# Last feed-forward of a decoder: rows of the first six blocks picked by TensorE, the other rows scattered and loaded in seven transfers, and most sine products on GpSimd

## The chip, the cores and the metric

The kernel runs on one core of a Trainium2 chip. The metric is the device time in microseconds of one execution, the median of several runs. The trace is one profiled execution, with all times counted from the start of its span.

## What is computed

A decoder of four layers on x of 2 x 512 rows of 128 values. Each layer adds a self-attention, a cross-attention to 32 context rows and a feed-forward, each on the layer-normed rows. Only the last feed-forward is changed. It is a mixture of 16 experts, of which each row takes the best two:

```python
scores = jnp.einsum('btd,nd->btn', x, router_w) + router_bias
topv, topi = jax.lax.top_k(scores, 2)
weights = jax.nn.softmax(topv, axis=-1)
mag = jnp.einsum('td,ndh->tnh', fx, bank_mag)        # h = 256
freq = jnp.einsum('td,ndh->tnh', fx, bank_freq)
hidden = jnp.tanh(mag) * jnp.cos(softplus(freq) + 0.1 + bank_phase[None, :, :])
out_all = jnp.einsum('tnh,nhd->tnd', hidden, bank_down)
out = weighted sum of the two chosen experts' rows
out = out * rsqrt(mean(out * out) + 1e-6) * norm_w     # added to x
```

## The kernel before, in words

Every layer part is a block of code per engine, and a barrier of all engines stands between parts. The last one, `routed_experts` (from L2023), works as follows. All tiles are 128 rows, all values float32 unless told otherwise.

**Routing.** TensorE norms' transposes and the router give scores of 1024 rows for 16 experts. `choose` (VectorE) finds the two best and marks them. `count_ranks` (TensorE) counts for each row how many earlier rows chose the same expert. `give_slots` (VectorE) turns this into a slot for each of the 2048 (row, choice) pairs: blocks of 128 slots, block j < 16 holds expert j's first 128 rows, blocks 16 to 30 are further blocks, whose expert (`name_owners`) depends on the data. It also makes `rank_hot` and `block_hot`, GpSimd multiplies (`mark_origins`), TensorE sums the two into a table (`place`), and `point` (VectorE) reads from it which row each slot takes (`source_at`) and to which place its answer goes (`target_at`). SyncE has meanwhile stored the normed rows in device memory (L2434).

**Blocks.** GpSimd's `take` issues for each of 31 blocks an indirect DMA that gathers 128 rows into `block_x` (L2151), all of them ahead of any other work of its queue; then `give_back` issues for each block, after `y_copied`, an indirect DMA that scatters its answers (L2158).

**Steps.** The blocks are worked in nine steps of 2, 4, 4, 4, 4, 4, 4, 3 and 2. For a step s of four blocks:

- TensorE: `block_T` transposes the rows (bank 6), `freq` and `mag` multiply them with the up weights (banks 0 to 3 by turns, banks 4 and 5), `down` multiplies the hidden values with the down weights (bank 7). Each float32 matmul of 128 columns is two instructions in the trace. Its order in iteration s is freq(s+1), block_T(s+2), mag(s+1), down(s-1).
- VectorE: `sizes` (absolute value, L2261), `softplus` (L2268), `turns` (phase L2274, u L2280, `whole` L2282, fraction L2284), `times_sine` (L2290), `copy_y` (L2295). Its order in iteration s is softplus(s), turns(s), sizes(s+1), copy_y(s-2), times_sine(s-1).
- ScalarE: Exp and Ln for the softplus (L2235, L2237), Tanh (L2244), Sin (L2251), with two table loads a step, and the copy of the transposed rows (L2228). Its order in iteration s is Exp and Ln of s, Tanh of s, Sin of s-1, copy_xT(s+2); copy_xT(0) and copy_xT(1) stand ahead of the loop.
- SyncE: loads of the up weights (256 KB a block) and down weights (129 KB a block). There are two slots of four blocks for up weights and three for down weights. `load_up(s)` waits for mag of s-2, `load_down(s)` for down of s-3; the queue's order is load_up(s), load_down(s), load_up(s+1).

**End.** SyncE waits for all scatters, loads the answers into `y2` in four transfers, ScalarE and VectorE weigh and add the two shares, square, take means, and GpSimd raises to the power -1/2 (L2495); then the residual is added and stored in two halves.

`keep_busy(core, pe, n)` issues n matmuls of 256 columns (two instructions each) whose result nobody reads; six stand ahead of each layer norm's transposes.

## Time and profile before

| | |
|---|---|
| Median of three runs | 1006.78 us (1006.16 to 1008.92) |
| Profiled execution | 1009.46 us |
| Its span, first to last instruction | 1007.7 us |
| Start of the last feed-forward | 862.3 us |
| Busy in the span: TensorE / VectorE / ScalarE / GpSimd | 76 / 57 / 44 / 37 % |
| Indirect DMAs issued by GpSimd | 31 gathers, 31 scatters |
| Weight blocks streamed in the last feed-forward | 31 x (256 + 129) KB |

The busy shares are averages over the whole decoder; what the change can do is read from the last 145 us. The chain of waits (the work that ended last, followed back from the last instruction) reaches back exactly to the barrier at 862.3 us. PE is TensorE's matmuls, PEld its weight loads, DVE VectorE, ACT ScalarE, POOL GpSimd, SPq the DMA queue of SyncE. The granted clock of TensorE is given as a share of 2.4 GHz: 1.00 is 2.4 GHz, 0.50 is 1.2.

### The profile page before, as it was taken

The page shows a single profiled execution, that of the slowest core. Times are in us where ns is not written, and L with a number is a line of the kernel's source. Part 1 is how long each engine was busy: PE and PEld are TensorE (multiplying, and loading weights), DVE is VectorE, ACT ScalarE, POOL GpSimd, SP SyncE. Part 2 cuts the span into 40 slices and gives each one's busy share as a digit, 9 for nine tenths or more (in the row PEclk, how much of TensorE's full clock was granted, in tenths as well). Part 3 has the DMA queues.
Part 4 walks back from the last instruction along what each step waited for, and adds up shares of the span by engine and source line. Part 5 has one row for each costly group of instructions (what it writes and reads, how often), then busy time and mean ns, then how long its engine had stood idle before and what let it go on. Part 6 is the DMA issues. An engine that isn't in the chain of part 4 may idle for free. (4 is left out here: it accounts for less than half of the span.)

```text
span 1007.7 us, 14790 instructions
## 1 busy us (share of the span) xinstructions
PE 769.3 (76%) x5228; PEld 463.0 (46%) x5228; DVE 578.3 (57%) x1424; ACT 444.8 (44%) x671; POOL 368.0 (37%) x742
## 2 busy tenths in 40 slices
PE   4799777799568878999988888765779977457760
PEld 2545364644332245667762222352444544347660
DVE  6978336510584167211158988378688837637772
ACT  3277613231147733322232877524237743137751
POOL 5467336200355531000042232120347633278572
PEclk9699978899788998999995999975769999757885
DMA  8330000000014001111001300000014000437632
GB/s 292 108 98 31 2 1 0 1 1 0 1 32 127 32 1 43 32 43 42 10 17 48 108 19 1 1 1 1 17 48 121 7 2 0 137 81 153 186 100 78
DMA packets 33630, 50.83 MB, mean 50 GB/s; under 512 B 4181, under 2 KB 22869, under 8 KB 33305
## 3 DMA queue, kind: packets, MB, share of 16 engines
q1 hardware_dynamic: 31576, 45.87, 14.8%
q0 software_dynamic: 1984, 4.07, 2.1%
q8 instruction: 39, 0.64, 0.3%
q14 instruction: 31, 0.25, 0.1%
HBM read 37.41 MB, written 12.52 MB: 50 GB/s over the span
## 5 line engine op out<-in xcount | busy, mean ns | idle before, releaser
L744 ACT ACTIVATE l_attn_probs<-psum 128x1024 f32<-128x1024 f32 (+3 forms) x256 | 189.9, 789 | 66.7 <-PE psum L685 66.0
L845 DVE TENSOR_REDUCE l_attn_maxes<-psum 128x1 f32<-128x512 f32 (+2 forms) x320 | 183.4, 630 | 36.6 <-PE psum L665 22.6
L702 PE MATMUL psum<-l_attn_probs,l_attn_v_now 128*32 128x512 f32 (+3 forms) x1024 | 110.4, 504 | 12.1 <-POOL l_attn_probs L566 9.0
L661 PE MATMUL psum<-heads_kT,heads_qT 64*128 64x512 bf16 (+3 forms) x384 | 103.5, 357 | 20.3 <-DVE l_attn_maxes L845 14.6
L138 POOL TENSOR_TENSOR rstd<-var_eps,minus_half 128x4 f32<-128x4 f32 x24 | 24.7, 1027 | 248.6 <-DVE var_eps L124 248.6
L566 POOL TENSOR_SCALAR_AFFINE_SELECT l_attn_probs<-l_attn_probs 128x256 f32<-128x256 f32 x192 | 79.9, 424 | 80.6 <-ACT l_attn_probs L744 78.3
L145 PE MATMUL psum<-constants 128*128 128x256 f32 x184 | 60.6, 496 | 32.5 <-PEq L1560 11.6
L685 PE MATMUL psum<-l_attn_q2T,heads_kT 64*128 64x512 bf16 (+3 forms) x384 | 68.8, 345 | 8.5 <-ACT l_attn_q2T L798 4.2
L163 ACT COPY x_normed_T<-psum 128x512 f32<-128x512 f32 x24 | 13.7, 587 | 117.8 <-PE psum L153 117.7
L145 PEld LDWEIGHTS psum<-constants 128*128 128x128 f32 x184 | 45.6, 257 | 43.3 <-issue 34.4
L1757 ACT ACTIVATE l_ffn_hT<-psum 128x1024 f32<-128x1024 f32 x32 | 32.7, 1023 | 67.8 <-PE psum L1735 67.8
L1765 DVE SCALAR_TENSOR_TENSOR l_ffn_acc<-psum,l_ffn_gates,l_ffn_acc 128x128 f32<-128x128 f32 x64 | 18.0, 344 | 77.3 <-PE psum L1748 77.3
L1735 PE MATMUL psum<-x_normed_T,l_ffn_w 128*128 128x512 f32 x128 | 59.0, 617 | 0.9 <-DVE l_ffn_probs L1821 0.9
L1748 PEld LDWEIGHTS psum<-l_ffn_w,l_ffn_hT 128*128 128x128 f32 x512 | 58.2, 192 | 2.9 <-issue 2.9
L1748 PE MATMUL psum<-l_ffn_w,l_ffn_hT 128*128 128x128 f32 x512 | 58.4, 275 | 0.0
L685 PEld LDWEIGHTS psum<-l_attn_q2T,heads_kT 64*128 64x128 bf16 x384 | 19.3, 94 | 77.0 <-ACT l_attn_probs L744 39.8
L661 PEld LDWEIGHTS psum<-heads_kT,heads_qT 64*128 64x128 bf16 x384 | 31.4, 97 | 48.8 <-DVE l_attn_maxes L845 39.7
L665 PEld LDWEIGHTS psum<-ident_halves_bf,mask_halves_bf 64*128 64x128 bf16 x512 | 39.6, 101 | 18.0 <-issue 5.0
L665 PE MATMUL psum<-ident_halves_bf,mask_halves_bf 64*128 64x64 bf16 x512 | 46.2, 199 | 0.0
L2174 PE MATMUL psum<-l_ffn_xT,l_ffn_w_up 128*128 128x128 f32 x248 | 41.0, 334 | 6.3 <-DMA l_ffn_w_up<-in_l_up 4.3
L2158 POOL DMA_INDIRECT l_ffn_answers<-l_ffn_block_x,l_ffn_target_at x31 | 38.4, 1237 | 19.9 <-DVE l_ffn_block_x L2295 12.0
L2174 PEld LDWEIGHTS psum<-l_ffn_xT,l_ffn_w_up 128*128 128x128 f32 x248 | 38.8, 246 | 8.3 <-issue 4.7
(341 smaller groups left out, 1462.9 us busy)
## 6 DMA issues: line engine op xcount, KB each, us to landing
l_ffn_w_up<-in_l_up SPq DMA_DIRECT2D x31, 256.0 KB
l_attn_stacks<-l_attn_split SPq DMA_DIRECT2D x24, 192.0 KB, 2.9
heads_qT<-l_attn_stacks SPq DMA_DIRECT2D x24, 192.0 KB
heads_kT<-l_attn_stacks SPq DMA_DIRECT2D x24, 192.0 KB
l_ffn_w<-in_l_w SPq DMA_DIRECT2D x16, 256.0 KB, 3.0
l_ffn_w_down<-in_l_down SPq DMA_DIRECT2D x31, 129.0 KB, 2.9
l_attn_stacks<-l_attn_split SPq DMA_DIRECT2D x24, 128.0 KB, 2.6
constants<-in_consts SPq DMA_DIRECT2D x1, 1686.0 KB, 6.7
```

What stands on the lines that cost most here:

```text
L145: pe.matmul(core.bank[7][:, 0:BANK // 2], core.ident, core.const["mask_halves"], start=True, stop=True)
L566: pool.affine_select(at, at, [[0, 2], [1, P]], ALU.is_ge, 0.0, base=0, channel_multiplier=-1)\
L661: last = pe.matmul(out, heads_of(qT, g, h // 2, half)[:, qt * P:(qt + 1) * P], heads_of(kT, g, h // 2, half)[:, 0:width], start=True, stop ...
L665: last = pe.matmul(out[:, at:at + STACK], core.mask_halves[rows_of(half), part, :], core.ident_halves[rows_of(half), :], start=False, stop ...
L685: last = pe.matmul(core.bank[2 + 2 * (u % 2) + half][:, 0:SEQ - q_from], heads_of(kT, g, pair, half)[:, kt * P:(kt + 1) * P], queries[:, q ...
L702: last = pe.matmul(core.bank[6][32 * h:32 * h + 32, q_from:SEQ], v_now[g % 2][:, kt, h, :], probs[(g * TPB + kt) % 3][:, h, q_from:SEQ], s ...
L744: act.activation(probs[(g * TPB + kt) % 3][:, 2 * pair:2 * pair + 2, q_from:SEQ], core.psum[:, b0:b0 + 2, 0:SEQ - q_from], ACT.Square if S ...
L845: dve.tensor_reduce(maxes[g % 2][:, qt, heads[0]:heads[-1] + 1:2], ring_bank(item)[:, 0:len(heads) * width].rearrange("p (h w) -> p h w", ...
L1735: last = pe.matmul(core.bank[2 + 2 * (c % 2) + b], w1[p][:, c * P:(c + 1) * P], core.xnT[:, b * SEQ:(b + 1) * SEQ], start=True, stop=True)
L1748: last = pe.matmul(core.bank[6 + b][:, t * P:(t + 1) * P], hT[p][:, c, at:at + P], w2[p][:, c * D:(c + 1) * D], start=c == 0, stop=c == C - 1)
L2158: pool.indirect_dma_start(answers, bass.IndirectOffsetOnAxis(ap=target_at[:, j:j + 1], axis=0), block_x[:, j, :], None).then_inc(spread_ou ...
L2174: last = pe.matmul(products(bank)[:, chunk(i, c)], w_up[:, up_at(s) + i, at:at + P], xT[s % 2][:, i * P:(i + 1) * P], start=True, stop=True)
```

## The change

- **Rows of blocks 0 to 5** (steps 0 and 1) are no longer gathered. VectorE makes for each of these blocks a one-hot matrix, `hots`, of 8 x 128 columns (`pick_rows`), and TensorE multiplies the eight tiles of normed rows with it (`pick`); what comes out is already transposed.
- **Rows of blocks 6 to 30**: GpSimd scatters the normed rows to their slots in device memory, `core.slots`, in 16 indirect DMAs as soon as the slots are known (`scatter`). SyncE waits for all of them and loads the blocks of steps 2 to 8 in seven transfers (`take`). `core.slots` is filled with zeros in the first layer by one transfer from a new constant.
- So `rank_hot`, `mark_origins`, `place` and `point` serve only the way back. They move: `sort` behind the picks, `mark_origins` behind the scatters, `place` behind mag(2), `point` and `make_gates` behind times_sine(0). `down(0)` waits for `targets`, as `place` now uses bank 7.
- **Up weights** get a third slot, and SyncE's order becomes load_up(s), load_down(s-1).
- **times_sine** of steps 2 to 8 goes to GpSimd, whose order becomes times_sine(s), give_back(s-1). `copy_y(s-2)` moves to between softplus(s) and turns(s). copy_xT(1) moves behind Ln of step 0.
- Two more `keep_busy`, of 8 and 16 matmuls, stand around `count_ranks`.
- At the end, the squares and mean squares of batch 0 come ahead of the shares of batch 1. `y2` and the one-hot matrices share memory with the `angle` and `hidden` tiles.

```diff
-    STEP, UPS, DOWNS, ANGLES, TAKEN = 4, 8, 12, 3, 2
+    STEP, UPS, DOWNS, ANGLES, PICKED, HOTS = 4, 12, 12, 3, 2, 3
...
         def load_up(sp, s, experts_at):
-            if s >= 2:
-                sp.wait_ge(m_ps.handle, m_ps.at(s - 1))
+            if s >= UPS // STEP:
+                sp.wait_ge(m_ps.handle, m_ps.at(s - UPS // STEP + 1))
...
-        def take(pool, s):
...
+        def scatter(pool):
+
+            pool.wait_ge(core.consts_loaded, 32)
+            pool.wait_ge(core.sig("ln_xn").handle, core.sig("ln_xn").at(TILES))
+            pool.wait_ge(slots_known.handle, slots_known.at(1))
+            for n in range(PAIRS):
+                pool.indirect_dma_start(core.slots, bass.IndirectOffsetOnAxis(ap=slot_at[:, n:n + 1], axis=0),
+                                        core.xn[:, n % TILES, :], None).then_inc(scattered.handle, 16)
+
+        def take(sp, s):
+            first, n = blocks_of[s][0], len(blocks_of[s])
+            sp.dma_start(block_x[:, first:first + n, :],
+                         core.slots[first * P:(first + n) * P, :].rearrange("(b p) d -> p b d", p=P))\
+              .then_inc(taken[s - PICKED], 16)
...
+        def pick(pe, s):
+
+            if s >= 1:
+                pe.wait_ge(xT_ready.handle, xT_ready.at(s))
+            for i, j in enumerate(blocks_of[s]):
+                pe.wait_ge(hot_done.handle, hot_done.at(j + 1))
+                for t in range(TILES):
+                    last = pe.matmul(core.bank[6][:, i * P:(i + 1) * P], core.xn[:, t, :], hots[j % HOTS][:, t, :],
+                                     start=t == 0, stop=t == TILES - 1)
+                last.then_inc(picked_ps.handle, 1)
...
         def down(pe, s):
             if s >= 1:
                 pe.wait_ge(y_copied.handle, y_copied.at(s))
+            else:
+                pe.wait_ge(targets.handle, targets.at(1))
...
+            dve.tensor_copy(slot_at[:, :], slot[:, :]).then_inc(slots_known.handle, 1)
+            dve.scalar_tensor_tensor(key[:, :, :], ranks, 1.0, marks[:, 0:TILES, :], ALU.add, ALU.mult)\
+               .then_inc(keyed.handle, 1)
+            dve.wait_ge(keyed.handle, keyed.at(1))
+
+        def pick_rows(dve, blocks):
+
+            for j in blocks:
+                if j >= HOTS:
+                    dve.wait_ge(picked_ps.handle, picked_ps.at(j - HOTS + 1))
+                dve.scalar_tensor_tensor(hots[j % HOTS], spread(key[:, :, j], 2, P), -1.0,
+                                         spread(w[:, L3F["ramp"]], 1, TILES), ALU.add, ALU.is_equal)\
+                   .then_inc(hot_done.handle, 1)
...
             @block_.sync
...
+                load_down(sp, 1, fixed(1))
+                load_up(sp, 2, fixed(2))
+                load_down(sp, 2, fixed(2))
+                sp.wait_ge(scattered.handle, scattered.at(16 * PAIRS))
+                for s in range(PICKED, STEPS):
+                    take(sp, s)
...
+                for s in range(3, STEPS + 1):
...
+                        load_up(sp, s, experts_at[s])
+                    if s > 3:
+                        load_down(sp, s - 1, experts_at[s - 1])
...
             @block_.tensor
...
+                keep_busy(core, pe, 8, bank=2)
                 count_ranks(pe)
-                place(pe)
-                block_T(pe, 0)
+                keep_busy(core, pe, 16, bank=2)
+                pick(pe, 0)
                 freq(pe, 0)
-                pe.wait_ge(targets.handle, targets.at(1))
                 mag(pe, 0)
-                block_T(pe, 1)
+                pick(pe, 1)
...
+                    if s == 1:
+                        place(pe)
...
             @block_.gpsimd
...
+                scatter(pool)
                 mark_origins(pool)
...
                 for s in range(STEPS):
-                    give_back(pool, s)
+                    if s >= 2:
+                        times_sine(pool, s)
+                    if s >= 1:
+                        give_back(pool, s - 1)
+                give_back(pool, STEPS - 1)
...
             @block_.vector
...
                 give_slots(dve, link)
-                point(dve, link)
+                pick_rows(dve, range(HOTS + 1))
+                sizes(dve, 0)
+                pick_rows(dve, range(HOTS + 1, FIRST))
                 name_owners(dve, link)
-                make_gates(dve, link)
-                sizes(dve, 0)
+                sort(dve, link)
                 for s in range(STEPS):
                     softplus(dve, s)
+                    if s >= 2:
+                        copy_y(dve, s - 2)
                     turns(dve, link, s)
                     if s + 1 < STEPS:
                         sizes(dve, s + 1)
-                    if s >= 2:
-                        copy_y(dve, s - 2)
-                    if s >= 1:
+                    if s == 1 or s == 2:
                         times_sine(dve, s - 1)
+                    if s == 1:
+                        point(dve, link)
+                        make_gates(dve, link)
                 copy_y(dve, STEPS - 2)
-                times_sine(dve, STEPS - 1)
...
         def load_rest(sp):
...
+            sp.wait_ge(core.consts_loaded, 16)
+            sp.dma_start(core.slots.rearrange("(b p) d -> p b d", p=P), spread(core.const["zeros"], 1, L3_BLOCKS))\
+              .then_inc(core.consts_loaded, 16)
```

## Rows read from the trace of the kernel before

**Rows 1.** Busy time, granted clock and transfers in four stretches (columns in the first line)
```profile
core 0: us, PE busy (x) PEld busy (x) DVE busy (x) ACT busy (x) POOL busy (x), PEclk, DMA share, GB/s
862.00:870.00 8.00, 6.76 (x36) 5.14 (x36) 5.41 (x30) 1.17 (x2) 2.30 (x4) 1.00 0.81 256
874.00:883.00 9.00, 0.74 (x13) 0.67 (x12) 7.13 (x17) 0.00 (x0) 3.37 (x3) 0.50 0.03 9
922.00:932.00 10.00, 7.01 (x37) 6.72 (x37) 7.00 (x9) 5.55 (x6) 7.82 (x8) 0.67 0.97 159
```

**Rows 2.** Timeline of the routing: start us, length us, engine, line, operation, count
```profile
862.36 2.83 PE L145 MATMUL psum<-constants 128*128 128x256 f32 x12 [0.65 <-PEq L1405]
...
877.79 0.42 DVE L2338 TENSOR_REDUCE l_ffn_slot<-l_ffn_picked 128x16 f32<-128x256 f32 x1
...
885.34 0.18 DVE L2376 TENSOR_SCALAR l_ffn_source_at<-l_ffn_second 128x31 uint32<-128x31 f32 x1
...
886.40 1.23 POOL L2151 DMA_INDIRECT l_ffn_block_x<-l_ffn_rows,l_ffn_source_at  x1 [2.59 <-DVE l_ffn_source_at L2376]
...
892.42 3.79 PE L2174 MATMUL psum<-l_ffn_xT,l_ffn_w_up 128*128 128x128 f32 x16 [0.46 <-ACT l_ffn_xT L2228]
```

**Rows 3.** Chain of waits around step 1: start us, length us, what
```profile
897.93 6.05 DMA l_ffn_block_x<-l_ffn_rows,l_ffn_source_at
...
904.03 0.68 PE psum L2167 x4
...
906.62 1.06 ACT l_ffn_angle L2235
...
914.65 1.06 ACT l_ffn_angle L2235
```

**Rows 4.** Timeline of later steps, ScalarE and TensorE
```profile
919.02 1.05 ACT L2251 ACTIVATE l_ffn_sine<-l_ffn_angle 128x1024 f32<-128x1024 f32 x1
...
940.13 3.75 PE L2174 MATMUL psum<-l_ffn_xT,l_ffn_w_up 128*128 128x128 f32 x16 [3.46 <-DMA l_ffn_w_up<-in_l_up]
...
946.67 1.06 ACT L2235 ACTIVATE l_ffn_angle<-l_ffn_angle 128x1024 f32<-128x1024 f32 x1
...
969.84 0.63 ACT L2235 ACTIVATE l_ffn_angle<-l_ffn_angle 128x512 f32<-128x512 f32 x1
```

**Rows 5.** Chain of waits at the end, then DMA issues (KB each, us to landing)
```profile
972.69 1.23 POOL l_ffn_answers L2158
...
987.54 2.25 DMA l_ffn_answers<-l_ffn_block_x,l_ffn_target_at
...
l_ffn_y<-l_ffn_answers SPq DMA_DIRECT2D x4, 256.0 KB, 3.7
```

**Rows 6.** GpSimd's groups by form: count, busy us, mean ns, idle before
```profile
L1446 POOL TENSOR_TENSOR l_xattn_probs<-l_xattn_probs,l_xattn_inv 128x512 f32<-128x512 f32 x16 | 16.8, 1053 | 16.3 <-DVE l_xattn_inv L1374 16.3
...
L1435 POOL TENSOR_TENSOR x_resid<-x_resid,w_l_xattn 128x1024 f32<-128x1024 f32 x4 | 9.4, 2349 | 4.9 <-DVE x_normed L129 4.9
...
L394 POOL TENSOR_TENSOR l_attn_probs<-l_attn_qk 128x1024 f32<-128x1024 f32 x1 | 2.0, 1982 | 6.0 <-ACT l_attn_v L763 6.0
```

**Rows 7.** Layer 1: timeline of GpSimd, then VectorE's groups by form
```profile
279.47 2.79 POOL L441 TENSOR_TENSOR l_attn_probs<-l_attn_qk,l_attn_tables 128x1024 f32<-128x1024 f32 x1 [5.12 <-ACT l_attn_probs L751]
...
L396 DVE TENSOR_TENSOR l_attn_probs<-l_attn_probs 128x256 f32<-128x256 f32 x1 | 2.5, 2458 | 0.0
...
L396 DVE TENSOR_TENSOR l_attn_scratch<-l_attn_scratch 128x256 f32<-128x256 f32 x1 | 0.4, 425 | 0.0
```

**Rows 8.** Timeline of a fraction on VectorE and a gather issued in it
```profile
912.13 1.23 DVE L2284 TENSOR_TENSOR l_ffn_angle<-l_ffn_angle,l_ffn_whole 128x1024 f32<-128x1024 f32 x1
912.52 1.65 POOL L2151 DMA_INDIRECT l_ffn_block_x<-l_ffn_rows,l_ffn_source_at  x1 [0.30 <-issue]
```

**Rows 9.** First layer: a stretch as in rows 1, and SyncE's timeline
```profile
25.00:30.00 5.00, 3.20 (x10) 2.75 (x11) 4.62 (x19) 0.58 (x1) 2.86 (x10) 0.50 0.61 239
...
38.90 1.65 SPq L352 DMA_DIRECT2D heads_qT<-l_attn_stacks  x2
```

71 lines of the change are left out of this document (30 added, 41 removed).

## The prediction

> **What bounds the kernel now.** I read four views in this order: the chain of waits, the timeline of the last feed-forward, the table of stretches, and the groups by line. The chain begins at 862.31 us, where the last feed-forward starts behind a barrier of all engines, and runs to the end of the span at 1007.7. So everything ahead is untouched but for one new transfer near the start, and the change is decided inside 145 us. That stage has three parts.
>
> *Routing.* Row norm, router, choice and slots take until 878.2; then the hot matrices, `mark_origins`, `place` and `point` give the source indices at 885.5, and GpSimd issues its first gather at 886.40 [rows 2]. Gathers follow each other every 1.25 us. The last one of step 2, issued at 897.93, lands only at 904.0, because it runs beside the 1 MB of `load_up(2)`. That landing releases `block_T(2)`, then the copy of xT(2), and, since ScalarE works in order, the Exp of step 1 at 906.62 [rows 3]. I call the start of step s's Exp t(s).
>
> *Steps.* From t(1) = 906.62 to t(2) = 914.65 it is 8.03 us [rows 3], a closed ring of Exp, Ln, softplus, phase, u, `whole`, fraction and the next step's size. `copy_y` (0.68) and `times_sine` (1.21) stand between a size and the next softplus, while ScalarE computes Exp and Ln (2.15 us), and so cost nothing. Later periods are longer: freq(5) waits for its up weights until 940.13, t(5) is 946.67, and t(8) is 969.84 [rows 4]. The seven periods sum to 63.2 us; six full ones at 8.03 and a short one of 6.2 would be 54.4. Late weights, and TensorE behind them at the lower clock, cost about 9 us.
>
> *Tail.* GpSimd is behind with the scatters: it issues twelve from 972.69 on, 1.27 us apart, the last at 987.54, and that one lands 2.25 us later at 989.79 [rows 5]. Loading, norm and store take the remaining 17.9 us.
>
> **Routing after the change.** Slots are known at 878.2, and the copy into `slot_at` adds 0.2. From the source indices to the first gather it was 0.9 us (885.5 to 886.40 [rows 2]), so the first of 16 scatters goes at 879.3. The first takes 0.3 more than the spacing of 1.27 [rows 5], so the last is issued at 879.3 + 0.3 + 15 x 1.27 = 898.7 and lands 2.25 to 2.9 later: 901.3. SyncE waits for all 16, then issues the seven loads of `take`, each read in 512-byte rows; the first is 256 KB. The nearest row is the 256 KB loads of `y2` in the tail, 3.7 us in the median with four in flight [rows 5]; the first of a queue is a little quicker, and I take 3.3 behind 0.2 of SyncE's own: `block_T(2)` at 904.8, against 904.03 now. Bounds: 903 (as quick as the scatter's 2.25) to 907.5 (the 6.05 of a gather beside 1 MB of weights [rows 3]). From there transposes, copy and table load take 2.6, as now: **t(1) = 907.4**, 0.8 later.
>
> TensorE's new path fits below this. `keep_busy` of 8, in 16 instructions of 2.83 / 12 = 0.236 us [rows 2], ends at 869.4 + 3.8 = 873.2, before the marks; the 16 after the ranks fill 874.6 to 882.2. Each picked block is 16 instructions of 128 columns, 2.0 us at full clock (half of the 3.79 that 16 took at 892.42 with the clock at its lower level [rows 1, 2]). Blocks 0 and 1 end at 886.2 (their hot matrices, 1.22 each on VectorE, are there at 880.0 and 881.2), freq(0) and mag(0) at 888.6, the four blocks of step 1 at 896.6, freq(1) at 899. Behind the picks VectorE has `name_owners` 1.2 and `sort` 4.0, to 897.2, then softplus and turns of step 0 (2.5) and sizes(1), to 901.1. All this is done ahead of 904.8. So the start of freq(0) some 5.8 us before 892.42 is worth nothing: the 16 scatters end last. `keep_busy` and `place` (1.2 us in step 1) cost nothing under that cover; without it they would cost their 2 and 1 us. `mark_origins`, moved behind the scatters on GpSimd, is through by 904.5, and `place` needs it at 914.
>
> **Steps after the change.** (1) The third slot of up weights, and `load_up` ahead of `load_down` in SyncE's queue, end the waits of freq(4) and freq(5): load_up(5) needs only m_ps(2) and y_ps(0), some 10 us before freq(5) wants it. SyncE stands in line behind `load_down`'s wait for y_ps(s-3), as before; that comes over 8 us ahead of `turns(s)`. Cost zero; with that cover gone the old stalls of 3 to 4 us each return. (2) `copy_y` moves between softplus and phase, where nothing covers it: +0.7 in each step from s = 2, so the ring is 8.73. (3) In step 1 `times_sine(0)`, `point` and `make_gates` (0.69 + 1.1 + 0.63) are slightly more than Exp and Ln, and copy_y(0) waits for `down(0)`, which waits for `targets`: 0.3 each, less the narrow copy. With t(2) = 907.4 + 8.05 = 915.45 this gives t(3) = 924.4.
>
> (4) `times_sine` of steps 2 to 8 goes to GpSimd. A 1024-wide product of two SBUF operands takes 1.98 or 2.35 us there [rows 6]; on VectorE it was 1.21 in covered time. What decides is what it does to VectorE. In layer 1 such a product was handed to GpSimd at 279.47, in the middle of a VectorE product; the next VectorE product, 256 wide, then took 2.46 us, where the same size elsewhere takes 0.43 [rows 7]. GpSimd's own 2.79 is 0.6 of waiting and about 2.15 of work. So these instructions exclude each other for their whole length, and GpSimd won the 0.03 us gap between two instructions of VectorE. In a steady step the sine of s-1 ends 5.42 us after t(s) (919.02 + 1.05 - 914.65 [rows 3, 4]). VectorE, with `copy_y` in front, is then between u and `whole`, and the fraction still lies ahead. GpSimd gets in at the next gap, and VectorE waits about 2.1 us. The ring becomes 8.73 + 2.1 = **10.83**. Bounds for this cost: 0 (no exclusion here) to 2.35; I take 2.1 since rows 7 are the same pairing.
>
> The Trainium skill, SBUF — State Buffer, "SBUF: two separate sides", says that the pair of SBUF ports shared by the two engines is an exclusive lock, also against a one-source VectorE instruction in a two-port mode, which `whole` would be. Rows 7 bear out the first half, for two-source products. Were `whole` free of it, the product would start beside it and the fraction would lose only 1.4, 0.7 less in each step; no row read here separates the two.
>
> From t(3) on: t(4) = 935.2, t(5) 946.1, t(6) 956.9, t(7) 967.8; step 7 has three blocks and step 8 two, 6.9 + 2.1: t(8) = 976.8, against 969.84. Then come Exp, Ln, softplus, copy_y and turns of 512 columns; sin(7) ends at 980.9, its product (768 wide, 1.6) at 982.6.
>
> GpSimd's queue is now product(s), scatters(s-1). In the steps it keeps up: 2.1 and four scatters of 1.27, or 6.4 for the four where VectorE's products cross them (0.95 becomes 1.65 [rows 8]), are below 10.8. At the end it doesn't: behind product(7) four scatters (to 988.0), product(8), 512 wide (1.05, to 989.2), three scatters (to 993.2), then two, the last issued at 994.8 and landed at **997.0**, against 989.79: +7.2. `down(8)` and its copy, at 991.8, hide beside them.
>
> Tail: squares of batch 0 move ahead of the shares of batch 1. The two mean_sq come in the same order behind about the same VectorE work; I take +0.2, bounds -0.5 and +0.7.
>
> Zero fill of `core.slots`: 31 x 64 KB = 2.03 MB, some 6 us. The first loads end near 28 us (0.61 of the engines' time in 25 to 30), the fill near 34; the first `lay_out` starts at 38.90 [rows 9]. Taken as 0, bounds 0 and +3.
>
> Sum: 1007.7 + 7.2 + 0.2 = 1015.1 for the span, +7.4. The profiled execution took 1009.46, 1.8 above its span and 2.7 above the median of the three runs, 1006.78; 7.4 on that median is **1014.2 us**.
>
> **The rivals.** (A) *The products don't meet*: the sine comes after the fraction has begun, or GpSimd doesn't exclude VectorE. Ring 8.73, t(8) = 966.2; product(7) waits for scatters until 971.8, and GpSimd's queue ends with an issue at 985.8, landed 988.0: -1.8 + 0.2, 1005.2 us. For it: the sine would have to be only 0.9 us later. Against: rows 7. It decides below a hold of 0.4 us a step. (B) *Half met*, `whole` not excluded: 5 x 0.7 less, 1010.7. (C) *Quick scatters on top of (A)*: t(1) at 905, 1002.6. Against: sizes(1) can't come before 901. (D) *TensorE at the lower clock in the picks*: now it has 0.50 in 874 to 883 [rows 1]; six blocks at 3.79 take 22.7 us, xT(1) comes at 909, sizes(1) at 914, t(1) 7 us later: 1021. Against: it had 1.00 while it was busy in 862 to 870, and the new work leaves it few gaps. (E) *The change doesn't do what it says*: up weights stay late since the transfers are full (0.97 in 922 to 932 [rows 1]), one stall of 3.5 a step at its worst; two of them fit the 2.1 us holds, leaving +3, 1017. Against: half of what filled them then were gathers.
>
> **How the numbers follow.** Forecast 0.54 (own range 1010.5 to 1018.5: holds of 1.9 to 2.35 over six steps, `block_T(2)` from 903 to 907.5), A 0.18, B 0.10, C 0.07, D 0.06, E 0.05. The range, 1003.5 to 1019.0, takes in A, B and E and leaves out C and D. Less than 0.3% (1003.8 to 1009.8) can hardly be told from no change. Faster: C and a part of A, 0.12; same: the rest of A and the low end of B, 0.22; slower 0.66.
>
> **What would show it.** Right: fractions (L2284 now) or `whole` of 2.8 to 3.3 us in place of 1.23 and 0.69, periods near 10.8 from t(3), no wait of freq(4) and freq(5) for a transfer, `block_T(2)` near 905. Wrong: fractions of 1.23 us (A); 3.8 us a picked block (D); `turns` waiting for down weights; pair 1 of the first attention waiting for its heads.

## The result, and the profile after

The changed kernel takes 1014.29 us, the median of five runs (1013.62 to 1017.12). The kernel before took 1006.78 beside it (five runs, 1002.97 to 1008.92). The ratio is 1.008, with a 95% interval of 1.0058 to 1.0101: 7.5 us slower, which is small but clear of the noise. The forecast was 1014.2.

The profiled execution of the changed kernel took 1014.13 us with a span of 1012.2, against 1009.46 and 1007.7. Those spans differ by only 4.5, because the last feed-forward began 2.5 us earlier in this profile. That start wanders: over the changed kernel and the experiments it lay between 857.5 and 861.6, in no order that follows the edits. So times of the stage are counted below from its own start, the first row-norm statistics on VectorE: 862.35 before (the barrier's end, as the matmuls of [rows 2]) and 859.82 after. From there to the end of the span it was 145.4 us and is now 152.4: +7.0 in the stage itself.

The page of the changed kernel, its first two parts (busy time of each engine; granted clock in tenths over 40 slices):

```profile
span 1012.2 us, 15062 instructions
PE 783.7 (77%) x5366; PEld 475.1 (47%) x5366; DVE 587.1 (58%) x1422; ACT 445.0 (44%) x671; POOL 363.8 (36%) x734
...
PEclk9599979799778998999995999975869999979865
```

The shares hardly moved, though 7 us were lost. They are means over the whole decoder and say nothing here. The table of stretches (columns as in [rows 1]) shows what changed:

```profile
874.00:883.00 9.00, 8.54 (x56) 7.79 (x55) 6.40 (x10) 0.59 (x2) 5.25 (x4) 1.00 0.07 24
883.00:892.00 9.00, 9.00 (x80) 8.82 (x80) 6.92 (x13) 2.33 (x3) 7.47 (x6) 1.00 0.13 44
892.00:902.00 10.00, 2.07 (x17) 1.86 (x16) 4.23 (x7) 2.47 (x3) 8.15 (x11) 0.87 0.14 48
902.00:912.00 10.00, 7.44 (x41) 7.20 (x42) 2.50 (x3) 6.51 (x7) 0.10 (x1) 0.61 1.02 308
922.00:932.00 10.00, 7.56 (x66) 7.21 (x64) 8.78 (x9) 8.89 (x9) 4.02 (x2) 1.00 0.57 176
```

TensorE has the full clock in the picks (1.00 where [rows 1] had 0.50), and all its work there is done by 894.8. Then it stands for 9.5 us: about 6.0 of GpSimd's 8.15 us in 892 to 902 are the scatters that everything waits for, the rest is `mark_origins` behind them. In 922 to 932 the transfers take 0.57 instead of 0.97, and TensorE's clock is 1.00 instead of 0.67. So the two parts of the change that concern TensorE and the weights do what they say. (The clock is not higher everywhere: in 942 to 952 it is 0.74, where it was 0.80 before.)

**Routing.** The timeline of the changed kernel, GpSimd, VectorE, SyncE's queue, TensorE and ScalarE (L2375 is a hot matrix, L2389 `rank_hot`; start us, length us, engine, line, operation, count, idle before and its releaser):

```profile
876.53 1.63 POOL L2157 DMA_INDIRECT l_ffn_slots<-x_normed,l_ffn_slot_at  x1 [12.96 <-DVE l_ffn_slot_at L2365]
878.13 1.22 DVE L2375 SCALAR_TENSOR_TENSOR l_ffn_hidden<-l_ffn_key,w_l_ffn 128x1024 f32<-128x1024 f32 x1
878.46 1.72 POOL L2157 DMA_INDIRECT l_ffn_slots<-x_normed,l_ffn_slot_at  x1 [0.30 <-issue]
...
884.27 0.96 POOL L2157 DMA_INDIRECT l_ffn_slots<-x_normed,l_ffn_slot_at  x1 [0.30 <-issue]
884.62 1.21 DVE L2375 SCALAR_TENSOR_TENSOR l_ffn_angle<-l_ffn_key,w_l_ffn 128x1024 f32<-128x1024 f32 x1
...
890.16 2.35 DVE L2389 TENSOR_TENSOR l_ffn_rank_hot<-l_ffn_rank,w_l_ffn 128x1024 bf16<-128x1024 f32 x2
890.32 1.89 POOL L2157 DMA_INDIRECT l_ffn_slots<-x_normed,l_ffn_slot_at  x1 [0.30 <-issue]
...
898.85 0.96 POOL L2157 DMA_INDIRECT l_ffn_slots<-x_normed,l_ffn_slot_at  x1 [0.30 <-issue]
901.08 4.34 SPq L2162 DMA_DIRECT2D l_ffn_block_x<-l_ffn_slots  x7
904.25 1.12 PE L2188 MATMUL psum<-constants,l_ffn_block_x 128*128 128x128 f32 x4 [9.50 <-DMA l_ffn_block_x<-l_ffn_slots]
...
907.29 1.06 ACT L2261 ACTIVATE l_ffn_angle<-l_ffn_angle 128x1024 f32<-128x1024 f32 x1
```

The chain is the forecast one: sixteen scatters, SyncE, the first load, `block_T(2)`, the Exp of step 1. But from the first issue to the last it is 22.3 us; fifteen steps of 1.27 and the 0.3 of the first would be 19.3. Five issues took 1.63, 1.72, 1.13, 1.78 and 1.89 in place of 0.96 (1.27 for the first). Each of them began while VectorE was inside an instruction that reads two SBUF operands: four in hot matrices, one in `rank_hot`. What counts is the order. The issue at 878.46 began 0.33 into a hot matrix that still had 0.89 to go, and took 0.76 longer. The one at 884.27 began 0.35 ahead of a hot matrix and took its usual 0.96, and so did the one at 880.49, 0.12 ahead of another. So an issue that comes second waits out what is left of VectorE's instruction, all but about 0.13 us. t(1) comes 47.5 us after the stage's start, against 44.3 before [rows 3]: 3.2 later, where 0.8 was forecast.

**Steps.** One turn of the steady state, from the timeline of the changed kernel (L2277 is the sine, L2308 `whole`, L2316 `times_sine`, L2310 the fraction, L2287 the next sizes, L2220 `down`):

```profile
938.05 0.68 DVE L2321 COPY l_ffn_block_x<-psum 128x512 f32<-128x512 f32 x1
...
939.11 1.05 ACT L2277 ACTIVATE l_ffn_sine<-l_ffn_angle 128x1024 f32<-128x1024 f32 x1
...
940.11 0.69 DVE L2308 TENSOR_SCALAR l_ffn_whole<-l_ffn_angle 128x1024 f32<-128x1024 f32 x1
940.24 2.76 POOL L2316 TENSOR_TENSOR l_ffn_hidden<-l_ffn_hidden,l_ffn_sine 128x1024 f32<-128x1024 f32 x1 [2.13 <-ACT l_ffn_sine L2277]
...
940.83 3.25 DVE L2310 TENSOR_TENSOR l_ffn_angle<-l_ffn_angle,l_ffn_whole 128x1024 f32<-128x1024 f32 x1
...
943.14 3.75 PE L2220 MATMUL psum<-l_ffn_w_down,l_ffn_hidden 128*128 128x128 f32 x16 [1.14 <-POOL l_ffn_hidden L2316]
...
944.11 1.22 DVE L2287 TENSOR_SCALAR l_ffn_angle<-psum 128x1024 int32<-128x1024 int32 x1
945.37 1.06 ACT L2261 ACTIVATE l_ffn_angle<-l_ffn_angle 128x1024 f32<-128x1024 f32 x1 [3.44 <-DVE l_ffn_angle L2287]
```

The sine ends at 940.16, 0.05 after `whole` began. GpSimd's product is listed from 940.24 on and ends at 943.00, 2.20 us after `whole` did. It takes 2.76, where experiment 2 shows 2.34 for it with no such instruction beside it. Then it goes ahead of the fraction, which is listed as running 3.25 us where its work is 1.23 [rows 8]. When it ends, sizes and Exp follow without a gap: the 2.03 us are on the ring. Five fractions are like this, those of steps 3 to 7 (four of 3.25 and a 768-wide one of 3.02 in place of 0.96). `whole` keeps its 0.69 each time.

The starts of Exp, counted from the stage's start, are 44.3, 52.3, 60.3, 71.9, 84.3, 92.5, 101.4, 107.5 before for steps 1 to 8, and 47.5, 55.5, 64.3, 74.9, 85.5, 96.2, 106.6, 115.3 after. Before, two periods of 11.58 and 12.43 with late weights stand among ones near 8. After, those from step 3 on are 10.65, 10.64, 10.64 and 10.38, and 8.77 for the narrower step 7, with no wait of `freq(4)` or `freq(5)` for a transfer. The wait of 3.46 us [rows 4] is gone, and a smaller loss in every step has taken its place.

**End.** The chain of waits of the changed kernel, its last part:

```profile
971.25 2.33 POOL l_ffn_hidden L2316
...
973.75 1.53 POOL l_ffn_answers L2169
...
979.43 1.99 POOL l_ffn_hidden L2316
...
986.39 1.27 POOL l_ffn_hidden L2316
...
992.94 2.26 DMA l_ffn_answers<-l_ffn_block_x,l_ffn_target_at
995.21 0.39 SPq L2491
```

GpSimd's queue of products and scatters runs without a gap from 971.25, the product of step 6, on; the forecast had it full from the product of step 7. Its last scatter begins 133.1 us after the stage's start in place of 125.2 (987.54 [rows 5] less 862.35): +7.9. From SyncE's load of the answers to the end it is 17.0 us instead of 17.9. All of this 0.9 lies in the final store: up to it both kernels take 13.1, so the new order of the tail gained nothing.

### The profile page after: what moved, and what is told of

The parts are those of the page before. It is cut to its first block and busy times, and to the rows that moved or that the text cites. A ratio compares the mean times of both kernels' runs of the same rounds, so it can differ in the third digit from the quotient of the medians.

```text
span 1012.2 us, 15062 instructions
## 1 busy us (share of the span) xinstructions
PE 783.7 (77%) x5366; PEld 475.1 (47%) x5366; DVE 587.1 (58%) x1422; ACT 445.0 (44%) x671; POOL 363.8 (36%) x734
## 5 line engine op out<-in xcount | busy, mean ns | idle before, releaser
L145 PE MATMUL psum<-constants 128*128 128x256 f32 x232 | 71.2, 472 | 32.4 <-PEq L1560 11.6
L145 PEld LDWEIGHTS psum<-constants 128*128 128x128 f32 x232 | 54.5, 243 | 44.1 <-issue 34.2
L2169 POOL DMA_INDIRECT l_ffn_answers<-l_ffn_block_x,l_ffn_target_at x31 | 35.3, 1138 | 26.3 <-DVE l_ffn_block_x L2321 18.1
L2195 PE MATMUL psum<-l_ffn_xT,l_ffn_w_up 128*128 128x128 f32 x248 | 35.7, 305 | 9.2 <-ACT l_ffn_hidden L2270 8.0
L798 ACT COPY l_attn_q2T<-psum 128x1024 bf16<-128x1024 bf16 x24 | 24.3, 1011 | 38.8 <-PE psum L611 38.8
```

The costliest lines, as they stand in the source:

```text
L145: pe.matmul(core.bank[bank][:, 0:BANK // 2], core.ident, core.const["mask_halves"], start=True, stop=True)
L2169: pool.indirect_dma_start(answers, bass.IndirectOffsetOnAxis(ap=target_at[:, j:j + 1], axis=0), block_x[:, j, :], None).then_inc(spread_ou ...
L2195: last = pe.matmul(products(bank)[:, chunk(i, c)], w_up[:, up_at(s) + i, at:at + P], xT[s % 2][:, i * P:(i + 1) * P], start=True, stop=True)
```

## The experiments

Each experiment was measured beside the kernel before on its own chip, where that took 1005.74 to 1006.75 us. So experiments are best compared by their ratios; differences of medians can be off by up to 1 us. "Last scatter" is the start of the last scatter of answers, counted from the stage's start: 125.2 before, 133.1 after.

**1. Products back on VectorE.**

```diff
-                    if s >= 2:
-                        times_sine(pool, s)
...
-                    if s == 1 or s == 2:
+                    if s >= 1:
                         times_sine(dve, s - 1)
```

> The changed kernel with one part undone: all sine products on VectorE again, behind the next step's size. Theory (exclusion): in the changed kernel the fraction took 3.25 us in five full steps and 3.02 in step 7 instead of 1.23 and 0.96, 2.03 lost in each of six. Without the GpSimd product the fractions take 1.23, the ring goes from 10.64 to about 8.7, t(8) comes 12 us earlier counted from t(3) less the last one, and GpSimd has only scatters, so the last scatter is issued 13 to 14 us earlier: about 1000.6 us. Rival (the product costs only its own length in GpSimd's queue): only the tail shrinks, by product(7) and product(8), 2.0 + 1.3 us: about 1011.

Measured: 1008.76 us against 1005.74, ratio 1.0022 (1.0001 to 1.0043), so 5.5 better than the change (5.8 by the ratios). All full-width fractions are back at 1.23: the product on GpSimd was what they waited for. But the periods are 8.61, 10.11, 10.16, 9.94 and 8.93, not 8.73. The timeline of this kernel, TensorE, VectorE and ScalarE, and the granted clock of that stretch (columns as in [rows 1]):

```profile
932.87 3.51 PE L2220 MATMUL psum<-l_ffn_w_down,l_ffn_hidden 128*128 128x128 f32 x16 [2.59 <-DVE l_ffn_hidden L2316]
...
936.42 0.69 DVE L2321 COPY l_ffn_block_x<-psum 128x512 f32<-128x512 f32 x1 [1.39 <-PE psum L2220]
936.48 1.02 ACT L2270 ACTIVATE l_ffn_hidden<-psum 128x1024 f32<-128x1024 f32 x1 [1.41 <-PE psum L2220]
...
932.00:942.00 10.00, 7.52 (x52) 7.36 (x52) 7.39 (x9) 7.13 (x8) 5.39 (x5) 0.83 0.60 192
```

A wait that was not forecast stands under the first. `down` comes after 2.6 us in which TensorE had nothing to do, and takes 3.5 us where it takes 2.02 at the full clock. `copy_y` waits 1.39 for it, and in its new place, ahead of the phase, that wait is on the ring. In its old place, behind the next sizes, it was beside Exp and Ln.

**2. The product waits for the next fraction.**

```diff
                     if s >= 2:
+                        if s + 1 < STEPS:
+                            pool.wait_ge(frac_done.handle, frac_done.at(s + 2))
                         times_sine(pool, s)
```

> The changed kernel with one wait added: GpSimd starts the sine product of a step only when VectorE has finished the fraction of the next step. The product stays on GpSimd and starts about 1 us later at the least. Theory (exclusion by timing): the product now falls beside the size and the softplus, which read PSUM; the fractions take 1.23 us, the ring falls to about 8.7, t(8) comes 9 to 10 us earlier, the last scatter about 10: 1004.5 us. Rival (GpSimd is simply slow, its product late for down): a later product makes each step longer still or leaves it, 1014 to 1020 us.

Measured: 1014.46 (1.0088, 1.0071 to 1.0105), no better than the change; the rival holds. Fractions are at 1.23 again, yet the periods are 10.0, 9.88, 9.54, 8.38 and 9.24. The timeline, GpSimd, TensorE and VectorE:

```profile
932.51 2.34 POOL L2316 TENSOR_TENSOR l_ffn_hidden<-l_ffn_hidden,l_ffn_sine 128x1024 f32<-128x1024 f32 x1 [9.26 <-DVE l_ffn_angle L2310]
...
934.99 3.24 PE L2220 MATMUL psum<-l_ffn_w_down,l_ffn_hidden 128*128 128x128 f32 x16 [2.38 <-POOL l_ffn_hidden L2316]
...
938.27 0.69 DVE L2321 COPY l_ffn_block_x<-psum 128x512 f32<-128x512 f32 x1 [1.16 <-PE psum L2220]
```

The product of 2.34 us, twice VectorE's, is now late itself; `down` follows it, mostly at the lower clock (2.0 to 3.6 us), and `copy_y` waits for `down`. The loss has only moved. Part of this profile's loss is another: its first scatter of rows went 19.0 us after the stage's start, not 16.7. TensorE's clock fell to 0.50 in 866 to 870, and the ranks stood behind the first new `keep_busy`, which took 6.6 us.

**3. copy_y back behind the sizes, products left on GpSimd.**

```diff
-                    if s >= 2:
-                        copy_y(dve, s - 2)
                     turns(dve, link, s)
                     if s + 1 < STEPS:
                         sizes(dve, s + 1)
+                    if s >= 2:
+                        copy_y(dve, s - 2)
```

> The changed kernel with one other part undone: copy_y stands behind the next step's size again, so u, whole and the fraction of a step start 0.7 us earlier; the products stay on GpSimd. Theory: in the changed kernel the product is handed to GpSimd at t + 5.52 while whole runs from t + 5.38 to 6.07; 0.7 us earlier the fraction has begun at t + 5.40, so the product is handed over 0.1 us after it, must wait for it, and VectorE loses nothing: ring 8.0 as long as GpSimd keeps up. Product (1.1 of waiting + 2.1) and four scatters (5.8) make 9.0 of GpSimd, more than 8.0, so GpSimd falls behind and later products slip into u or whole again in some steps; I expect a ring between 8.0 and 9.5 and 999 to 1007 us. Rival (the GpSimd product costs 2 us a step wherever it falls): only the 0.7 of copy_y goes, ring 9.9, 1009.5 us.

Measured: 1006.70 against 1005.74 (1.0011, 0.9994 to 1.0029), 7.6 better than the change and inside the range given. Fractions 1.23, periods 8.35, 8.02, 8.02, 8.36, 9.01. The timeline, VectorE and GpSimd:

```profile
929.26 1.22 DVE L2310 TENSOR_TENSOR l_ffn_angle<-l_ffn_angle,l_ffn_whole 128x1024 f32<-128x1024 f32 x1
929.27 3.42 POOL L2316 TENSOR_TENSOR l_ffn_hidden<-l_ffn_hidden,l_ffn_sine 128x1024 f32<-128x1024 f32 x1 [2.20 <-ACT l_ffn_sine L2277]
```

Without the 0.7 us of `copy_y` ahead of it, the fraction starts 0.01 us before GpSimd's product, and now it is the product that waits: 3.42 instead of 2.34. It ends 2.21 after the fraction, as it ended 2.20 after `whole` in the changed kernel. Its delay is hidden. Only in this one step do the two meet; in the next four GpSimd is still at its scatters, and its products begin some 0.85 us after the fraction is over. So the hold on VectorE is a matter of who comes first, and `copy_y` decided it.

**4. Both back.** Edits 1 and 3 together.

> The changed kernel with both of these undone: products on VectorE, copy_y behind the size. What is left of the change is the picking, scattering, loading, the third slot of up weights and the order of the tail. Theory: ring 8.03 in all full steps, 0.7 us a step below the kernel with only the products moved back, over six steps 4 us: about 996.5 us, 10 below the kernel before, of which 9 are the weight stalls that the third slot removes. Rival (copy_y in front of the phase is free, since ScalarE or TensorE sets the period): no difference between the two, 1000.6 us.

Measured: 1003.55 (0.9971, 0.9952 to 0.9991). The expected 996.5 was 7 us too low. `down` still takes 3.63 and 3.43 us in two steps and gives periods of 9.66 and 8.92 (Tanh waits 2.12 for the first), 2.5 us together. Another 3.1 is t(1), at 47.4 instead of 44.3, which the expectation left out. But it is 10.7 better than the change, and 2.2 better than the kernel before: what remains of the change is worth having.

**5. Without keep_busy.**

```diff
-                keep_busy(core, pe, 8, bank=2)
                 count_ranks(pe)
-                keep_busy(core, pe, 16, bank=2)
```

> The changed kernel without its two new keep_busy of 8 and 16 matmuls around the ranks. Theory: they hold the clock (1.00 from 862 to 892 in the changed kernel) for picks that have slack: in the changed kernel freq(1) is done 10 us before block_T(2) comes, so even with the first picks at the lower clock t(1) stays where the scatters put it: 1014 us, no difference. Rival (D of the prediction): all six picks at 3.8 us, xT(1) some 11 us later, t(1) later by 1 to 5 us: 1016 to 1019 us.

Measured: 1015.93 against 1006.51 (1.0109, 1.0081 to 1.0137), 1.6 above the change by the medians (2.9 by the ratios); the intervals overlap. In the trace the first scatter goes 17.45 after the stage's start instead of 16.71 and the last one 40.94 instead of 39.03, and t(1) is at 49.4 instead of 47.5. In 874 to 883 the clock is 0.57, not 1.00. The picks have slack, but the ranks, which lead to the slots, don't; and one more scatter issue is lengthened (six, by 4.2 us in all, instead of five by 3.0).

**6. Two slots of up weights, SyncE's old order.**

```diff
-    STEP, UPS, DOWNS, ANGLES, PICKED, HOTS = 4, 12, 12, 3, 2, 3
+    STEP, UPS, DOWNS, ANGLES, PICKED, HOTS = 4, 8, 12, 3, 2, 3
...
+                    load_up(sp, s, experts_at[s])
+                    load_down(sp, s, experts_at[s])
```

> The changed kernel with two slots of up weights again and load_up(s), load_down(s) in SyncE's queue as before. Theory (the exclusion covers it): with a ring of 10.64 us load_up(5) is issued near 931.5 and lands near 939, freq(5) is done by 942 and its size is wanted at 944, so no step gets longer: 1014.5 us. Rival (the third slot is worth its 3 to 9 us by itself, as the sum of the prediction took it off the kernel before): the waits of freq(4) and freq(5) return and the kernel takes 1017 to 1022 us.

Measured: 1017.14 (1.0110, 1.0081 to 1.0138). The stage took 152.7 us to the end of the span, 0.3 more than with three slots, and its periods are the same but for one of 11.23. Yet the wait for the weights of step 5 is back:

```profile
940.00 2.02 PE L2195 MATMUL psum<-l_ffn_xT,l_ffn_w_up 128*128 128x128 f32 x16 [3.57 <-DMA l_ffn_w_up<-in_l_up]
```

The period it falls in is 10.65 all the same: the held fraction covers it. So the third slot did end this wait, and in this kernel the wait costs nothing. The median is 2.9 above the change's, which the trace doesn't explain; the intervals overlap.

**7. Step 1 no longer waits for the rows of step 2.** On top of 4: `block_T(2)` behind mag(1), copy_xT(2) behind Ln of step 1.

```diff
                 for s in range(STEPS):
-                    if s + 2 < STEPS:
+                    if 1 <= s and s + 2 < STEPS:
                         block_T(pe, s + 2)
...
+                    if s == 0:
+                        block_T(pe, 2)
```

> The kernel with products on VectorE and copy_y back, and in addition the rows of step 2 asked for later: ScalarE copies xT(2) behind Ln of step 1, not ahead of its Exp, and TensorE transposes them behind mag(1). Theory (the 16 scatters gate t(1) only by this order): Exp of step 1 starts when its size is there, some 10 us earlier, and the landing gates only freq(2); t(2) comes 4 us earlier, less what the clock costs after TensorE's idle time: 1000 us against 1003.5. Rival (something else stands at that place as late): no difference, 1003.5.

Measured: 1001.67 (0.9959, 0.9939 to 0.9979). The interval overlaps that of 4 (0.9952 to 0.9991); the trace shows the gain. t(1) is at 36.6 instead of 47.4, and t(2) at 52.4 instead of 55.4: a step whose rows were picked long ago stood behind a copy that waited for the scatters. The last scatter is at 119.2 instead of 122.1.

**8. The product alone, in the kernel before.**

```diff
                 for s in range(STEPS):
-                    give_back(pool, s)
+                    if s >= 2:
+                        times_sine(pool, s)
+                    if s >= 1:
+                        give_back(pool, s - 1)
```

> The kernel before with one part of the change alone: sine products of steps 2 to 8 on GpSimd, in the order product(s), scatters(s-1). Theory (exclusion by timing): copy_y stands behind the size there, so the product is handed over after the fraction has begun; fractions stay at 1.23 us and the ring stays as it is, but GpSimd's queue gets 15 us of products and had some 10 us of idle time between its scatters, so the last scatter is issued about 5 us later: 1009 to 1013 us. Rival (a GpSimd product costs VectorE 2 us a step wherever it is placed): fractions of 3.25 us, 1016 us or more.

Measured: 1010.39 against 1006.13 (1.0045, 1.0023 to 1.0067): +4.3. No fraction is longer than 1.23. The timeline, VectorE, GpSimd and TensorE:

```profile
946.69 1.23 DVE L2284 TENSOR_TENSOR l_ffn_angle<-l_ffn_angle,l_ffn_whole 128x1024 f32<-128x1024 f32 x1
946.90 3.23 POOL L2290 TENSOR_TENSOR l_ffn_hidden<-l_ffn_hidden,l_ffn_sine 128x1024 f32<-128x1024 f32 x1
...
961.40 2.90 PE L2197 MATMUL psum<-l_ffn_w_down,l_ffn_hidden 128*128 128x128 f32 x12 [2.94 <-POOL l_ffn_hidden L2290]
```

With `copy_y` in its old place the product always comes second, as in experiment 3. It still costs: `down` and the scatters come behind a longer product, and the last scatter is at 127.9 instead of 125.2 (some 5 later was expected).

**9. TensorE kept at work before down.** On top of 4: five matmuls of 256 columns that nobody reads, in bank 0 or 2.

```diff
+                    if 2 <= s < STEPS - 1:
+                        pe.wait_ge(z_done.handle, z_done.at(s + 1))
+                        keep_busy(core, pe, 5, bank=2 * (s % 2))
                     if s >= 1:
                         down(pe, s - 1)
```

> The kernel with products on VectorE and copy_y back, and in addition five matmuls nobody reads, of 256 columns, in TensorE's idle time ahead of down in six steps. In that kernel down took 3.63 and 3.43 us in steps 3 and 5 and 2.02 in the others, and the period after a slow one was 9.7 and 8.9 instead of 8.0. Theory (down at the lower clock is what is late next): down takes 2.0 in every step, the periods are 8.0, the median falls by 2 to 3 us to 1001. Rival (the slow downs are covered): no difference, or 1 us slower where the dummies themselves delay down: 1003.5 to 1006.

Measured: 1000.88 (0.9945, 0.9926 to 0.9965). The table of stretches of experiment 4, then of this one (columns as in [rows 1]):

```profile
934.00:944.00 10.00, 7.96 (x55) 7.83 (x56) 8.32 (x9) 7.55 (x9) 7.11 (x5) 0.83 0.62 188
```

```profile
934.00:944.00 10.00, 10.00 (x78) 9.30 (x77) 8.90 (x10) 9.19 (x9) 7.47 (x6) 1.00 0.80 251
```

Every `down` of a four-block step takes about 2.02 from here on, the periods are 8.33, 8.02, 8.03, 8.02, 7.75, 7.03, and the last scatter is at 118.8, where experiment 4 had 122.1. That is the closed ring of the forecast, reached only once `down` is quick. The intervals of 4 and 9 overlap; the traces show the gain. Idle time alone doesn't say which `down` will be slow: in experiment 4 they took 3.63 and 3.43 after 2.58 and 3.11 us of idle TensorE, but 2.02 after 2.91.

**10. Experiment 4 with two slots.** The edit of 6 on top of 4.

> The kernel with products on VectorE and copy_y back, and with two slots of up weights and the old order of SyncE's queue. Here the ring is 8 us and nothing hides late weights. Theory: without the gathers beside them the up weights of step 5 land about 939, freq(5) wants them at 938.5, so a stall of about 1 us is left of the 3.5 before: 1004.5 us against 1003.55. Rival (the third slot is what removed the 8 us of the two long periods): 1008 us or more, with periods of 11 to 12 us again.

Measured: 1004.19 against 1006.13 (0.9982, 0.9960 to 1.0003), where 4 had 0.9971 (0.9952 to 0.9991). The timeline of TensorE shows what is left of the stalls of [rows 4]:

```profile
937.14 2.02 PE L2195 MATMUL psum<-l_ffn_xT,l_ffn_w_up 128*128 128x128 f32 x16 [1.36 <-DMA l_ffn_w_up<-in_l_up]
...
945.88 2.02 PE L2195 MATMUL psum<-l_ffn_xT,l_ffn_w_up 128*128 128x128 f32 x16 [1.50 <-DMA l_ffn_w_up<-in_l_up]
```

By the ratios the third slot is worth 1.1 us at this point, with intervals that overlap, and the traces don't show it: the last scatter is at 120.7 here and at 122.1 in experiment 4, whose two slow `down`s this profile lacks. So no gain of the third slot is shown. What changed is how long the weights take. From the first issue of `load_up(5)` to the start of `freq(5)`, which waits for it, it was 8.9 us before (931.21 to 940.13) and 8.0 in experiment 8, both with gathers; it is 5.6 in experiment 6 and 5.6 here (931.56 to 937.14), both without. Before, the last gather was issued at 928.57 and those around it took 5.0 to 6.6 us to land, so they still shared the start of that load. That makes them the likely reason, though no run takes out the gathers alone. Without them the weights are nearly in time in two slots as well.

**11. Experiments 7 and 9 together.**

> Candidate that should beat both: products on VectorE, copy_y back, the rows of step 2 asked for later, and the five idle matmuls ahead of down. Theory: the two gains add, since one lies at t(2) (55.4 to 52.4 from the stage's start) and the other in the periods after it (58.4 instead of 60 us from t(1) on): 998.5 us. Rival (both act through the same TensorE time): no better than the better of the two, 1000.9 us.

Measured: 997.20 (six runs, 995.54 to 997.53), ratio 0.9910 (0.9881 to 0.9940). The gains add: t(2) is at 52.2, the periods from there are 8.08, 8.09, 8.02, 8.03, 7.75, 7.03, and the last scatter is at 115.2. This ratio lies clear of that of experiment 4.

**12. Hot matrices from one SBUF operand.** On top of 11.

```diff
-                dve.scalar_tensor_tensor(hots[j % HOTS], spread(key[:, :, j], 2, P), -1.0,
-                                         spread(w[:, L3F["ramp"]], 1, TILES), ALU.add, ALU.is_equal)\
-                   .then_inc(hot_done.handle, 1)
+                for t in range(TILES):
+                    last = dve.tensor_scalar(hots[j % HOTS][:, t, :], w[:, L3F["ramp"]], 1.0, key[:, t, j:j + 1],
+                                             ALU.add, ALU.is_equal)
+                last.then_inc(hot_done.handle, 1)
```

> The kernel of the run before this one, but each hot matrix is made by eight instructions of 128 columns that read one array from SBUF (the ramp, against a column of keys as a scalar per partition) in place of one instruction of 1024 columns that reads two. Theory: GpSimd's scatter issues of 1.6 to 1.8 us in place of 0.96 are lengthened by VectorE instructions with two SBUF operands. Four of the five long ones (1.62, 1.72, 1.13, 1.77) stand beside hot matrices, and those go back to 0.96, 2.4 us in all: last scatter issued 36.6 us after the stage's start in place of 39.0. The hot matrices themselves take about 8 x 0.22 = 1.8 us in place of 1.22, which the scatters cover. t(2) comes some 2.4 earlier, and the median would be 995, from 997.2. Rival: any VectorE instruction of SBUF operands lengthens an issue, one-source ones too. Then issues beside the eight short instructions are as long or longer, the last scatter goes at 39.0 to 40.5, and the median is 997 to 999.

Measured: 995.81 (990.42 to 996.87, six runs) against 1006.75, ratio 0.9887 (0.9861 to 0.9914), the quickest of all. The timeline of its routing, GpSimd and VectorE:

```profile
878.30 1.27 POOL L2157 DMA_INDIRECT l_ffn_slots<-x_normed,l_ffn_slot_at  x1 [12.96 <-DVE l_ffn_slot_at L2365]
879.88 0.96 POOL L2157 DMA_INDIRECT l_ffn_slots<-x_normed,l_ffn_slot_at  x1 [0.30 <-issue]
880.85 1.65 DVE L2376 TENSOR_SCALAR l_ffn_hidden<-w_l_ffn,l_ffn_key 128x128 f32<-128x128 f32 x8
...
892.51 2.35 DVE L2390 TENSOR_TENSOR l_ffn_rank_hot<-l_ffn_rank,w_l_ffn 128x1024 bf16<-128x1024 f32 x2
893.04 1.52 POOL L2157 DMA_INDIRECT l_ffn_slots<-x_normed,l_ffn_slot_at  x1 [0.30 <-issue]
```

The matrices take 1.65 us each instead of 1.22, but issues beside them take 0.95 to 1.07 (1.27 for the first) instead of 1.13 to 1.77. Only the one beside the two-operand `rank_hot` is still 1.52.

The edit changed two things at once: the matrices read one array, and each instruction is short, 0.2 us. The number of operands isn't what decides, since `whole` reads one array too. In experiment 8 an issue that began while `whole` had 0.44 us to go took 1.28 (L2282 is `whole`):

```profile
963.88 0.56 DVE L2282 TENSOR_SCALAR l_ffn_whole<-l_ffn_angle 128x768 f32<-128x768 f32 x1
...
964.00 1.28 POOL L2158 DMA_INDIRECT l_ffn_answers<-l_ffn_block_x,l_ffn_target_at  x1 [0.30 <-issue]
```

An issue waits out the rest of the instruction it meets, and of a 0.2 us instruction little is left. That is the likelier reason; whether the short ones hold an issue at all is not shown. The last scatter of rows goes 37.07 after the stage's start, not 39.02 (36.6 expected), and t(2) is at 50.8, not 52.2. In the medians it is 1.4 less than in experiment 11, with overlapping intervals, so the speed-up is seen in the trace rather than in the times.

## Why the prediction came out

The mechanism that carries most of the number was right. That the number came out to 0.1 us is luck: routing was 2.4 us too short, steps 1.5 too long and the tail 1.1 too long, and they nearly cancel. One argument about cover was wrong as well.

- **The exclusion** was the right mechanism: product handed over inside `whole`, fraction held for 2.03 us (2.1 forecast), periods of 10.64 (10.83 forecast). Experiments 1 and 3 undo it from either side, and fractions fall back to 1.23. The held fractions are five, not the "six steps" of the forecast's range. The question left open there is settled: `whole` keeps GpSimd off. The product was handed over 0.05 after `whole` began and ended 2.20 us after `whole` did (943.00 and 940.80). Behind a fraction it ended 2.21 after that (experiment 3), and with nothing in its way it takes 2.34 in place of 2.76 (experiment 2). Rival B needed the product to start beside `whole`. The Trainium skill (SBUF — State Buffer, "SBUF: two separate sides") says that whoever starts first has the shared ports for its whole instruction, and that a VectorE instruction in a two-port mode counts too. The trace agrees with both halves: fractions of 3.25 behind the product, a product of 3.42 behind a fraction, and 2.76 behind `whole`.
- **Routing** was mis-sized: "0.8 later" was 3.2. The failed term is "15 x 1.27": it prices every issue from scatters of the tail, where VectorE has little to do. The forecast knew that an issue becomes 1.65 beside a VectorE product [rows 8] and used it for the scatters of the steps, but not here, where it put the hot matrices beside the scatters itself. It measured 3.0 us, and experiment 12 took 1.95 of it away. The rest is small: the first scatter and the loads came 0.2 and 0.7 earlier than forecast, and the step from `block_T(2)` to t(1) took 3.0 instead of 2.6, its transposes 1.12 us behind 9.5 of idle TensorE where they took 0.66 before. The Trainium skill (SBUF — State Buffer, "SBUF: two separate sides") says that GpSimd cannot write a DMA's descriptors while VectorE runs an instruction in a two-port mode. In this trace instructions with two SBUF operands hold an issue as well: 1.89 against 0.96.
- **Steps and tail** balance it. From t(1) to t(8) it took 67.9 us, 69.4 forecast: 0.15 to 0.5 less in each period from the second on, of which 0.07 is the hold of 2.03 in place of 2.1. The tail was 0.9 shorter, not 0.2 longer. In sum +3.2 + 4.7 (67.9 against 63.2) - 0.9 = +7.0 in the stage; the forecast was +7.4. The 0.9 is the final store's and no effect of the change.
- **"end the waits of freq(4) and freq(5)"**: the waits ended, but the third slot isn't the main reason. With two slots the wait comes back under the held fractions (3.57 us in experiment 6) and costs nothing there. In the quick ring of experiment 10 only waits of 1.4 and 1.5 us are left, and no gain of the slot is shown. The gathers that shared the transfers' time are the likely main reason (8.9 and 8.0 us for a load with them, 5.6 without), as the forecast's argument against rival E, "half of what filled them then were gathers", has it.
- **`keep_busy`** was counted only as a cost that the scatters cover. It also has a gain that the sum put at nothing: it speeds the ranks, which nothing covers. Experiment 5 shows 1.9 us at t(1): 0.7 from the ranks, the rest from one more lengthened issue and longer ones.
- **Cover taken for granted.** Rival A said that without the hold the ring would be 8.73 and the time 1005.2. Experiment 1 removed the hold and gave periods of 10.1. Behind the fraction stood `copy_y`'s wait for `down`, which runs at the lower clock after TensorE's idle time. The forecast moved `copy_y` and counted its 0.7 us, but not what it waits for. The same gap stood in the expectations of experiments 1, 2 and 4, which were 8, 10 and 7 us too low (in 4 it makes up some 2.5 of the 7).
- **Rival C's sum** is 0.2 off: 2.4 less than A's 1005.2 is 1002.8. Nothing hangs on it.
- **Zero fill** took 21.0 us from issue to landing (DMA issues of the changed kernel, below), much of it behind the first loads. It was issued at 14.57 and so landed near 35.6, where 34 was forecast. The first layer's heads then began 0.5 us later (39.44, not 38.90 [rows 9]), and the last feed-forward no later, so it cost nothing that can be seen at the end.

```profile
l_ffn_slots<-constants SPq DMA_DIRECT2D x1, 1984.0 KB, 21.0
```

## What to carry to other kernels

Moving work to GpSimd is not moving it off VectorE when both read SBUF: see which instruction of VectorE the hand-over falls into, and let the one on the critical path come first, by order rather than by luck. When an instruction moves, list what it waits for in its new place, and at what clock that producer runs. And before a good idea is dropped with a bad change, take it apart. What experiment 4 keeps of the change was worth 0.3%, hidden under a loss of 1.1%. A later copy, an engine kept at work and hot matrices made in short instructions, which the traces pointed to, gave 0.8% more.

## What was not expected of the hardware

- An indirect DMA's issue on GpSimd takes 0.96 us. When it begins inside a VectorE instruction whose operands all lie in SBUF it takes longer by what is left of that instruction less about 0.13: +0.76 with 0.89 left (hot matrix), +0.32 with 0.44 left (`whole`, one source). When it begins first, even 0.12 us ahead, it still takes 0.96. Beside size instructions, which read PSUM, nothing was added (0.96 with 0.43 left, at 884.27). Beside instructions of 128 columns and 0.2 us it took 0.95 to 1.07.
- At a gap of 0.03 us between two VectorE instructions, the GpSimd product that was already waiting, or just begun, got in every time, five of five. Where the fraction started 0.01 us ahead of the hand-over, VectorE kept its turn, and GpSimd's instruction took 3.42 us.
- `down` took 3.5 us after 2.6 us of idle TensorE, at a granted clock of 0.83 over its stretch, and 2.02 after ten instructions whose result nobody reads, at 1.00. The last scatter came 3.3 us earlier by it, and the ratio was 0.9945 instead of 0.9971, with overlapping intervals.
